# A graph layer's gathers: a second tile of every even block becomes column copies, and the sums are added up in PSUM

## Chip, core and metric

One core of a Trainium2 chip runs the whole program. The time is that of the device, in microseconds (us), the median of three runs. Engines: TensorE (PE; PEld is its weight load), VectorE (DVE), ScalarE (ACT), GpSimd (POOL), SyncE (SP).

## What is computed

`n = 12500` nodes with rows `x` of 128 floats, 212500 edges sorted by `dst`, each with a row of 128 floats:

```python
msg    = relu(concat(x[src], edge_attr) @ W_msg + b_msg)
summed = segment_sum(msg, dst, n);  counts = segment_sum(1, dst, n)
h = concat(x, summed / max(counts, 1)) @ W_upd + b_upd
h = (h - mean(h)) * rsqrt(var(h) + eps) * gamma + beta
out = layernorm(x + relu(h + x))
```

## The kernel before

At first TensorE makes y = x @ W_msg[0:128] + b_msg for all nodes, and stores it in DRAM as `y_rows`. `x` stays in SBUF, transposed (`x_all`, nodes along the free dimension). Then the edges go by in 104 blocks of 2048: 16 tiles of 128 edges, in 4 groups (s = 0 to 3) of 4 tiles. Blocks 6 to 101 run in a hardware loop of 24 passes with four blocks in each; even blocks are half 0, odd ones half 1.

For each tile but the last of a block, POOL gathers 128 rows of `y_rows` with an indirect DMA (L520) into `rows`, a ring of 8 groups, which is two blocks. Tile 15 of a block isn't gathered: its 128 columns of x are copied within SBUF, one by one, to `turned_x`, 64 by DVE (L1000) and 64 by ACT (L436), 16 each behind every group of the block before, and TensorE multiplies them (L624). A copy takes its place from a register; 16 registers are loaded from the block's list (`column_at`) by one instruction ahead of each 16 copies.

A group goes through the engines in this order:

- PE `edge_products` (L622): edges @ W_msg[128:256] into a PSUM bank of its own, `zp[s]`
- DVE: `msg = zp + rows` (L1035), once the rows are there
- ACT: relu on `msg` (L447), then its column copies; in groups 2 and 3 first a square root for the node update (L424), which waits for DVE
- PE `sum_group` (L630, L634): the messages and ones times a one-hot of 48 nodes, made by DVE (L859), into one of two banks
- DVE `accumulate` (L872): these 48 + 48 columns are added to `ring` in SBUF at an address from a register. The four addresses of a block are loaded at its head.

PE's order in a block is: products of group s, then sums of group s - 1, and behind those of s = 2 the three products (L653 to L655) of the node update of the block two before. A node update has 120 nodes and 13 steps on DVE: `first` (in group 1, carry over the columns that belong to the next 120 nodes), `second` (group 2), `third` and `fourth` (group 3), with two means and variances (L909, L914), two roots on ACT, and a clearing of the used segment (L968). All engines take their instructions in program order.

## Time and profile before

| | us |
|---|---|
| median of 3 runs | 2001.32 (2001.31 to 2002.0) |
| the profiled execution, its own time | 2006.81 |
| its span, first to last instruction | 2005.0 |
| POOL busy | 1501.9 (75%) |
| PE busy | 1594.3 (80%) |
| DVE busy | 1396.6 (70%) |
| ACT busy | 946.0 (47%) |
| mean granted TensorE clock | 0.612 of full speed |

The page was read from its chain of work that ended last and its costliest groups; then the waits of each engine in a stretch, and the instructions in order of time. Busy time leaves out register loads, branches and waits, so an engine's idle time is not all free: what is put down to "issue" is time in which nothing that the profile shows was waited for.

### The profile page before, as it was taken

What the parts mean: (1) busy time and instruction counts of PE and PEld (TensorE: products, weight loads), DVE (VectorE), ACT (ScalarE), POOL (GpSimd) and SP (SyncE); (2) the same over time, 40 slices, a digit from 0 to 9 for tenths busy, and PEclk for the clock granted to TensorE, in tenths of its full rate; (3) what the DMA queues carried; (4) which work ended last, traced back from release to release, by engine and by line L of the source; (5) the groups of instructions that cost most, each with busy time, mean ns of one, the idle gap of its engine ahead of it and who ended that gap; (6) DMA issues with size and microseconds to landing.
All of it is one profiled execution on the core that took longest, in us unless ns stands there. A gap on an engine that the chain in (4) does not pass through costs nothing.

```text
span 2005.0 us, 45381 instructions
## 1 busy us (share of the span) xinstructions
PE 1594.3 (80%) x9490; PEld 1549.3 (77%) x9490; DVE 1396.6 (70%) x9280; ACT 946.0 (47%) x6845; POOL 1501.9 (75%) x1575
## 2 busy tenths in 40 slices
PE   6989767777879777878878779878777887788776
PEld 5879767777878777878878779777777877788776
DVE  4467777767767667767767767667667667767674
ACT  1235555445455454454445444545545544545541
POOL 7777777777777777777777777777777777777773
PEclk8965677766555666555556655556666556556565
DMA  9744344434434334344344344343343343343341
GB/s 295 237 140 124 107 127 126 124 106 127 125 106 127 120 109 126 108 123 126 105 126 124 105 128 122 106 127 123 106 128 122 107 127 109 122 127 115 114 123 42
DMA packets 127598, 250.11 MB, mean 125 GB/s; under 512 B 46056, under 2 KB 85282, under 8 KB 113890
## 3 DMA queue, kind: packets, MB, share of 16 engines
q1 hardware_dynamic: 75337, 141.59, 21.3%
q0 software_dynamic: 50048, 102.60, 19.0%
q10 hardware_dynamic: 1921, 3.43, 0.6%
q14 instruction: 280, 2.29, 0.4%
q8 instruction: 12, 0.20, 0.0%
HBM read 234.43 MB, written 13.06 MB: 123 GB/s over the span
## 4 chain that ended last, share of the span: by engine, by line
POOL 72%; issue 23%; PE 2%; DVE 1%; DMA 1%; ACT 0%; POOLq 0%; SPq 0%; DVEq 0%
POOL rows L520 72%; PE banks L598 1%; DMA acc<-xT 1%; DVE acc L772 0%; DMA y_rows<-acc 0%; PE banks L624 0%; PE banks L622 0%; DMA rows<-y_rows,src_idx 0%; PE banks L609 0%; DVE most L788 0%; DVE least L786 0%; PE banks L653 0%; PE banks L630 0%; ACT rows L419 0%; DVE stats L909 0%
## 5 line engine op out<-in xcount | busy, mean ns | idle before, releaser
L520 POOL DMA_INDIRECT rows<-y_rows,src_idx x1468 | 1406.6, 958 | 447.7 <-issue 447.7
L630 PEld LDWEIGHTS banks<-onehot,msg 128*128 128x128 f32 x3328 | 667.4, 297 | 416.4 <-issue 273.7
L630 PE MATMUL banks<-onehot,msg 128*128 128x48 f32 x3328 | 684.0, 372 | 374.4 <-ACT msg L447 367.6
L622 PE MATMUL banks<-wm,edge_buf 128*128 128x128 f32 x3328 | 756.0, 397 | 0.0
L436 ACT ACTIVATE acc<-acc 128x4 uint8 x6208 | 633.4, 190 | 218.6 <-issue 215.6
L622 PEld LDWEIGHTS banks<-wm,edge_buf 128*128 128x128 f32 x3328 | 659.9, 293 | 0.0
L1000 DVE COPY acc<-acc 128x4 uint8 x6208 | 505.3, 197 | 183.6 <-issue 183.4
L447 ACT ACTIVATE msg<-msg 128x512 f32<-128x512 f32 x416 | 258.9, 622 | 278.0 <-DVE msg L1035 243.4
L1035 DVE TENSOR_TENSOR msg<-banks,rows 128x512 f32<-128x512 f32 x404 | 277.3, 686 | 149.8 <-DMA rows<-y_rows,src_idx 126.6
L424 ACT ACTIVATE stdev<-moments,eps 120x1 f32<-120x1 f32 (+1 forms) x206 | 60.7, 294 | 511.3 <-DVE moments L914 508.1
L859 DVE TENSOR_TENSOR onehot<-iota_f,dst_rel 128x192 f32<-128x192 f32 x416 | 146.4, 352 | 109.9 <-issue 106.1
L634 PEld LDWEIGHTS banks<-onehot,ones 128*128 128x128 bf16 x1664 | 161.1, 150 | 0.0
L634 PE MATMUL banks<-onehot,ones 128*128 128x48 bf16 x1664 | 138.3, 211 | 0.0
L872 DVE TENSOR_TENSOR acc<-acc,banks 128x96 f32 x416 | 103.5, 249 | 19.2 <-PE banks L634 16.2
L653 PE MATMUL banks<-wu,xT_buf 128*120 128x128 f32 x204 | 77.4, 483 | 0.0
L654 PE MATMUL banks<-wu,acc 128*120 128x128 f32 x210 | 66.3, 420 | 0.0
L909 DVE BATCH_NORM_STATS2 stats<-hid 120x6 f32<-120x128 f32 x204 | 60.0, 294 | 7.1
L520 POOL DMA_INDIRECT rows<-y_rows,first_idx x48 | 47.6, 992 | 14.9 <-issue 14.9
L920 DVE RECIPROCAL rstd<-stdev 120x1 f32<-120x1 f32 (+1 forms) x206 | 32.6, 158 | 37.3 <-ACT stdev L424 36.9
L624 PE MATMUL banks<-wm,acc 128*128 128x128 f32 x194 | 56.6, 391 | 0.0
L654 PEld LDWEIGHTS banks<-wu,acc 128*120 128x120 f32 x210 | 56.1, 322 | 0.0
L655 PEld LDWEIGHTS banks<-ident,acc 128*120 128x120 f32 x210 | 56.1, 322 | 0.0
(90 smaller groups left out, 721.4 us busy)
## 6 DMA issues: line engine op xcount, KB each, us to landing
edge_buf<-edgesT SPq DMA_DIRECT2D x104, 1024.0 KB
rows<-y_rows,src_idx POOLq DMA_INDIRECT x1468
acc<-xT SPq DMA_DIRECT2D x25, 256.0 KB, 6.5
y_rows<-acc SPq DMA_DIRECT2D x25, 256.0 KB, 5.2
xT_buf<-xT SPq DMA_DIRECT2D x102, 60.0 KB
x_buf<-x_rows SPq DMA_DIRECT2D x102, 60.0 KB
out<-out_buf SPq DMA_DIRECT2D x102, 60.0 KB
acc<-columns_of_blocks SPq DMA_DIRECT2D x97, 0.5 KB
```

What stands on the lines that cost most here:

```text
L436: ins = act.activation(x_bytes[:, 4 * to:4 * to + 4], x_bytes[:, bass.ds(value - COLUMN_BASE, 4)], ACT.Copy)
L447: act.activation(msg[:, s, :], msg[:, s, :], ACT.Relu).then_inc(relu_done, 1)
L520: pool.indirect_dma_start(into[:, j * F:(j + 1) * F], None, table, bass.IndirectOffsetOnAxis(ap=indices[:, tile:tile + 1].bitcast(U32), ax ...
L622: last = pe.matmul(z, edges[:, tile * P:(tile + 1) * P], wm[:, 1, :], start=True, stop=x_cols is None)
L630: pe.matmul(bank_sum, msg[:, s, j * F:(j + 1) * F], hot[:, j, :], start=(first and j == 0), stop=(final and j == GROUP - 1), skip_group_ch ...
L634: last = pe.matmul(bank_count, ones[:, :], hot[:, j, :].bitcast(BF16)[:, 1::2], start=(first and j == 0), stop=(final and j == GROUP - 1), ...
L653: pe.matmul(own, x_t(t), wu[:, 0, :], start=True, stop=True, skip_group_check=True)
L654: pe.matmul(summed, total(t), wu[:, 1, :], start=True, stop=True, skip_group_check=True)
L859: dve.tensor_tensor(onehot[:, s, :, :], iota_f[:, 0:WINDOW].unsqueeze(1).to_broadcast([P, GROUP, WINDOW]), dst_rel[:, b, s, :].unsqueeze(2 ...
L872: dve.tensor_tensor(ring[:, :, bass.ds(base, WINDOW)], ring[:, :, bass.ds(base, WINDOW)], sums[:, s % 2, 0:2 * WINDOW].rearrange("p (a w) ...
L1000: ins = dve.tensor_copy(x_bytes[:, 4 * to:4 * to + 4], x_bytes[:, bass.ds(value - COLUMN_BASE, 4)])
L1035: dve.tensor_tensor(msg[:, s, :], zp[:, s, :], rows[:, slot, :], ALU.add).then_inc(added[slot], 1)
```

## The change

- `COLUMN_TILES = (2, 1)`: even blocks leave two tiles out of the gather, odd blocks one as before. In an odd block DVE copies 28 columns and ACT 36 behind each group, each in two parts (16 and 12, 20 and 16); in an even block DVE 16, 16, 12, 12 and ACT 20, 20, 16, 16. The registers of a part are loaded right behind the copies of the part before, the first part's at the head of the block, and the lists start at a multiple of 64 bytes within `acc`, not at an odd multiple of 32.
- `sum_group` adds its products to one of four PSUM banks, one for 120 nodes, at addresses from registers that PE loads (four for a block), with no start flag. The products of the ones have 32 output rows, not 128. `accumulate` and its ring are gone. ACT copies a finished bank to `seg_sums` behind the relu of group 1 (`copy_segment`); DVE clears the bank in `third`.
- One one-hot instruction for a block. A node update has 12 steps; `first` moved to group 2, and `fourth` behind group 0 of the next block.
- The last blocks, the first ones and the fallback that follows `violation` are adapted.

```diff
-COLUMN_TILE = TILES - 1
-DVE_COLUMNS = 64
-ACT_COLUMNS = P - DVE_COLUMNS
+BANK = 512
+COLUMN_TILES = (2, 1)
+MOST_TILES = max(COLUMN_TILES)
+FIRST_COLUMN_TILE = TILES - MOST_TILES
+COLUMNS = MOST_TILES * P
+DVE_CHUNKS = (((16, 12),) * 4, ((16,), (16,), (12,), (12,)))
+ACT_CHUNKS = (((20, 16),) * 4, ((20,), (20,), (16,), (16,)))
+FIRST_COLUMN = tuple(COLUMNS - P * tiles for tiles in COLUMN_TILES)
+ACT_FIRST = tuple(FIRST_COLUMN[half] + sum(map(sum, DVE_CHUNKS[half])) for half in range(2))
+DVE_PARTS = tuple(sum(map(len, DVE_CHUNKS[half])) for half in range(2))
+ACT_PARTS = tuple(sum(map(len, ACT_CHUNKS[half])) for half in range(2))
+COUNTED = 32
...
-        STEPS = 13
+        STEPS = 12
...
+                    blocks_copied = i + half - LISTED // 2
+                    sp.wait_ge(dve_columns[1 - half], DVE_PARTS[1 - half] * blocks_copied + 1)
+                    sp.wait_ge(act_columns[1 - half], ACT_PARTS[1 - half] * blocks_copied + 1)
                     column_list(b + 1, 1 - half)
...
+            def copy_segment(i, half, bank, before):
                 b = block_of(i, half)
+                act.wait_ge(sums_ready, GROUPS * b)
+                if before:
+                    act.wait_ge(upd_step, STEPS * (b - 3) + 1)
+                act.activation(seg_sums[:, half, :, :].rearrange("p a n -> p (a n)"), banks[:, bank, 0:2 * SEG], ACT.Copy)\
+                   .then_inc(seg_copied, 1)
+            def relu(i, half, updates=True, ahead=False, listed=False, bank=None, before=True):
+                b = block_of(i, half)
+                slot = 1 - half
+                at = ACT_FIRST[slot]
+                chunks = ACT_CHUNKS[slot]
                 if ahead:
-                    act.wait_ge(columns_in[1 - half], 16 * (i + half - LISTED // 2 + 1))
+                    values = load_columns(slot, at, chunks[0][0])
                 for s in range(GROUPS):
 
+                    if s == GROUPS - 1 and listed:
+                        act.wait_ge(columns_in[half], 16 * (i + 2 - LISTED // 2))
                     act.wait_ge(added[GROUPS * half + s], i + 1)
                     act.activation(msg[:, s, :], msg[:, s, :], ACT.Relu).then_inc(relu_done, 1)
+                    if s == 1 and updates:
+                        copy_segment(i, half, bank, before)
                     if s >= 2 and updates:
                         square_root(b - LAG, s - 2)
                     if ahead:
-                        columns(i, half, s)
+                        following = chunks[s][1:] + (chunks[s + 1][:1] if s + 1 < GROUPS else ())
+                        for k, many in enumerate(chunks[s]):
+                            copy_columns(slot, at, values)
+                            at += many
+                            if k < len(following):
+                                values = load_columns(slot, at, following[k])
...
-                        tiles = min(tiles, GROUP - 1)
+                        tiles = min(tiles, GROUP - COLUMN_TILES[b % 2])
...
+            def load_places(first, groups):
+                return register_values(mybir.EngineType.PE, places[0:1, bass.ds(1 + first, groups)],
+                                       0, (SEGMENTS - 1) * BANK + NT - 1)
+            def sum_group(group, s, half, place):
                 pe.wait_ge(relu_done, group + 1)
-                pe.wait_ge(onehot_ready, group + 1)
-                if not first:
-                    pe.wait_ge(acc_done, group - 1)
-                window_sums(sums[:, bank, 0:WINDOW], sums[:, bank, WINDOW:2 * WINDOW], s, onehot[:, s, :, :])\
-                    .then_inc(sums_ready, 1)
+                for j in range(GROUP):
+                    pe.matmul(seg_places[:, bass.ds(place, WINDOW)], msg[:, s, j * F:(j + 1) * F],
+                              onehot[:, half, GROUP * s + j, :], start=False, stop=(j == GROUP - 1), skip_group_check=True)
+                for j in range(GROUP):
+                    last = pe.matmul(seg_places[0:COUNTED, bass.ds(place + SEG, WINDOW)], ones[:, 0:COUNTED],
+                                     onehot[:, half, GROUP * s + j, :].bitcast(BF16)[:, 1::2],
+                                     start=False, stop=(j == GROUP - 1), skip_group_check=True)
+                last.then_inc(sums_ready, 1)
...
+                block_places = load_places(GROUPS * b - 1, GROUPS)
...
-                    sum_group(group - 1, (s - 1) % GROUPS)
+                                  turned=turned_x[:, half, :] if turned else None, column_tiles=COLUMN_TILES[half]).then_inc(z_ready, 1)
+                    if s == 1:
+                        pe.wait_ge(onehot_ready, b + 1)
+                        pe.wait_ge(seg_zeroed, SEGMENTS if zeroed is not None else b + SEGMENTS - 2)
+                    sum_group(group - 1, (s - 1) % GROUPS, half if s else 1 - half, block_places[s])
...
+                    dve.wait_ge(sums_ready, GROUPS * (b - 1))
+                dve.tensor_tensor(onehot[:, half, :, :],
+                                  iota_f[:, 0:WINDOW].unsqueeze(1).to_broadcast([P, TILES, WINDOW]),
+                                  dst_rel[:, b, :, :].rearrange("p g j -> p (g j)").unsqueeze(2)
+                                  .to_broadcast([P, TILES, WINDOW]), ALU.is_equal).then_inc(onehot_ready, 1)
+            def zero_segments(first, past):
+                for k in range(first, past):
+                    dve.memset(segs[:, k, 0:2 * SEG], 0.0).then_inc(seg_zeroed, 1)
...
+            def run_block(i, half, early=False, updates=True, before=True, stores=True, listed=False, ahead=False,
+                          final=False, bank=None):
                 b = block_of(i, half)
+                slot_next = 1 - half
                 if updates:
-                    first, second, third, fourth = update_tile(b - LAG, half, [segment(seg), segment(seg + 1)],
-                                                               stats_ready[2 * half:2 * half + 2], i)
-                bases = bases_of(GROUPS * b - 1, GROUPS)
+                    def roll():
+                        dve.wait_ge(seg_copied, b - LAG + 1)
+                        if not before:
+                            return dve.nop()
+                        return add_overflow(seg_sums[:, half, :, :], seg_sums[:, 1 - half, :, :])
+                    first, second, third, _ = update_tile(b - LAG, half, bank, roll, stats_ready[2 * half:2 * half + 2], i,
+                                                          zeroed=bank - 4)
+                if updates and before:
+                    _, _, _, fourth = update_tile(b - LAG - 1, 1 - half, bank, None,
+                                                  stats_ready[2 * (1 - half):2 * (1 - half) + 2], i + half - 1,
+                                                  done_before=STEPS - 2)
+                at = FIRST_COLUMN[slot_next]
+                chunks = DVE_CHUNKS[slot_next]
+                make_onehot(i, half)
+                if ahead:
+                    values = load_columns(slot_next, at, chunks[0][0])
                 for s in range(GROUPS):
                     group = GROUPS * b + s
                     slot = GROUPS * half + s
-                    make_onehot(i, half, s)
-                    if s == 1 and updates:
-                        dve.wait_ge(acc_done, GROUPS * b)
+                    if s == 2 and updates:
                         first()
+                    if s == GROUPS - 1 and listed:
+                        dve.wait_ge(columns_in[half], 16 * (i + 2 - LISTED // 2))
+                    dve.wait_ge(sums_ready, GROUPS * (b - 1) + s + 1)
                     dve.wait_ge(z_ready, group + 1)
                     if not early:
 
                         blocks_before = i - 2 + half
                         tiles = tiles_with_edges(group) if final else GROUP
-                        if listed or s < GROUPS - 1:
+                        if b_is_listed(i) or s < GROUPS - 1:
                             tiles_before = GROUP * blocks_before
                         else:
-                            tiles_before = GROUP * (1 + half) + (GROUP - 1) * (i - LISTED // 2)
-                            tiles = min(tiles, GROUP - 1)
+                            tiles_before = GROUP * (1 + half) + (GROUP - COLUMN_TILES[half]) * (i - LISTED // 2)
+                            tiles = min(tiles, GROUP - COLUMN_TILES[half])
                         dve.wait_ge(gathered[slot], 16 * (tiles_before + tiles))
-                    if ahead and s == 0:
-                        dve.wait_ge(columns_in[1 - half], 16 * (i + half - LISTED // 2 + 1))
                     if early:
                         early_messages(slot, s)
                     else:
                         dve.tensor_tensor(msg[:, s, :], zp[:, s, :], rows[:, slot, :], ALU.add).then_inc(added[slot], 1)
                     if ahead:
-                        columns(i, half, s)
-                    if s == 1 and updates:
-                        dve.wait_ge(upd_step, STEPS * (b - LAG) + 1)
-                    accumulate(group - 1, (s - 1) % GROUPS, bases[s])
+                        following = chunks[s][1:] + (chunks[s + 1][:1] if s + 1 < GROUPS else ())
+                        for k, many in enumerate(chunks[s]):
+                            copy_columns(slot_next, at, values)
+                            at += many
+                            if k < len(following):
+                                values = load_columns(slot_next, at, following[k])
+                    if s == 0 and updates and before:
+                        if stores:
+                            fourth(out_stored[1 - half], 16 * (i + half - 2))
+                        else:
+                            fourth()
                     if s == 2 and updates:
                         if early:
                             dve.wait_ge(consts_in, 16 * 4)
                         second(node_in[half], 32 * i)
                     if s == 3 and updates:
                         third()
```

## Rows read from the trace of the kernel before

**Rows 1.** The page: chain that ended last by engine, and three of the costliest groups

```profile
POOL 72%; issue 23%; PE 2%; DVE 1%; DMA 1%; ACT 0%; POOLq 0%; SPq 0%; DVEq 0%
...
L520 POOL DMA_INDIRECT rows<-y_rows,src_idx x1468 | 1406.6, 958 | 447.7 <-issue 447.7
...
L436 ACT ACTIVATE acc<-acc 128x4 uint8 x6208 | 633.4, 190 | 218.6 <-issue 215.6
...
L1000 DVE COPY acc<-acc 128x4 uint8 x6208 | 505.3, 197 | 183.6 <-issue 183.4
```

**Rows 2.** Waits, 218 to 290 us: waited for, us in total, times, longest

```profile
DVE msg L1035 <- PE banks L624: 1.9, 4, 0.6
...
DVE rstd L920 <- ACT stdev L424: 1.1, 3, 0.4
```

**Rows 3.** Waits, 1000 to 1076 us

```profile
DVE msg L1035 <- DMA rows<-y_rows,src_idx: 4.9, 3, 2.4
```

**Rows 4.** One block in order of time: start, us, engine, instruction, idle before

```profile
237.72 0.18 DVE L914 BATCH_NORM_AGGREGATE moments<-stats 120x2 f32<-120x6 f32 x1
237.94 0.29 ACT L424 ACTIVATE stdev<-moments,eps 120x1 f32<-120x1 f32 x1 [2.29 <-DVE moments L914]
...
239.01 1.63 ACT L436 ACTIVATE acc<-acc 128x4 uint8 x16 [0.78 <-issue]
239.24 0.36 DVE L859 TENSOR_TENSOR onehot<-iota_f,dst_rel 128x192 f32<-128x192 f32 x1 [0.32 <-issue]
239.53 0.69 DVE L1035 TENSOR_TENSOR msg<-banks,rows 128x512 f32<-128x512 f32 x1
...
240.55 0.61 ACT L447 ACTIVATE msg<-msg 128x512 f32<-128x512 f32 x1
...
240.84 1.24 DVE L1000 COPY acc<-acc 128x4 uint8 x16 [0.62 <-issue]
241.29 1.94 PE L630 MATMUL banks<-onehot,msg 128*128 128x48 f32 x8 [3.36 <-ACT msg L447]
...
241.99 0.24 DVE L872 TENSOR_TENSOR acc<-acc,banks 128x96 f32 x1
...
242.15 0.35 DVE L859 TENSOR_TENSOR onehot<-iota_f,dst_rel 128x192 f32<-128x192 f32 x1
...
249.93 0.63 PE L624 MATMUL banks<-wm,acc 128*128 128x128 f32 x2
250.36 1.10 PE L630 MATMUL banks<-onehot,msg 128*128 128x48 f32 x8
250.71 0.69 DVE L1035 TENSOR_TENSOR msg<-banks,rows 128x512 f32<-128x512 f32 x1 [0.57 <-PE banks L624]
...
251.89 1.24 DVE L1000 COPY acc<-acc 128x4 uint8 x16 [0.49 <-issue]
...
255.10 0.18 DVE L914 BATCH_NORM_AGGREGATE moments<-stats 120x2 f32<-120x6 f32 x1
...
256.60 0.36 DVE L859 TENSOR_TENSOR onehot<-iota_f,dst_rel 128x192 f32<-128x192 f32 x1 [0.36 <-issue]
```

**Rows 5.** In order of time at ends of the loop's passes, DVE and ACT

```profile
222.04 0.40 DVE L859 TENSOR_TENSOR onehot<-iota_f,dst_rel 128x192 f32<-128x192 f32 x1 [4.00 <-issue]
...
294.18 0.36 DVE L859 TENSOR_TENSOR onehot<-iota_f,dst_rel 128x192 f32<-128x192 f32 x1 [3.46 <-issue]
...
665.01 1.63 ACT L436 ACTIVATE acc<-acc 128x4 uint8 x16 [0.78 <-issue]
...
669.85 0.63 ACT L447 ACTIVATE msg<-msg 128x512 f32<-128x512 f32 x1 [3.21 <-DVE msg L1035]
...
1953.75 0.36 DVE L859 TENSOR_TENSOR onehot<-iota_f,dst_rel 128x192 f32<-128x192 f32 x1 [0.22 <-issue]
...
1979.80 0.95 POOL L520 DMA_INDIRECT rows<-y_rows,src_idx  x1 [0.31 <-issue]
```

**Rows 6.** Busy us (x) of PE, PEld, DVE, ACT, POOL; PE clock; DMA share; GB/s

```profile
240.00:250.00 10.00, 8.71 (x47) 8.71 (x48) 8.28 (x65) 5.84 (x43) 7.55 (x9) 0.52 0.26 72
```

More of the change, by code:

```diff
@@ L84, in graph_layer @@
     SEG = NT + WINDOW
+    assert all(ACT_FIRST[half] + sum(map(sum, ACT_CHUNKS[half])) == COLUMNS for half in range(2))
+    assert 2 * SEG <= BANK and 2 * F + 1 <= 2 * SEG
     assert (NB - 2 - LISTED) % QUAD == 0 and LISTED % 2 == 0
@@ L715, in _ @@
             pe.wait_ge(column_f_made, 1)
-            pe.matmul(hp[0:NB, 0, 0:P], column_f, ident[:, :], start=True, stop=True,
-                      skip_group_check=True).then_inc(columns_turned, 1)
-            run_block(2, 0, seg=segment(2))
-            run_block(2, 1, seg=segment(3))
+            for c in range(MOST_TILES):
+                last = pe.matmul(banks[0:NB, c, 0:P], column_f[:, c, :], ident[:, :], start=True, stop=True,
+                                 skip_group_check=True)
@@ L896, in update_steps @@
                 x_t, xb, r, done = (v[0:NT, :, :] for v in (x_t, xb, r, done))
-                own = hp[0:NT, parts, 0:tiles * F].rearrange("p (t f) -> p t f", f=F)
-                if tiles == 1:
-                    summed = hp[0:NT, parts, F:2 * F].rearrange("p (t f) -> p t f", f=F)
-                    counted = hp[0:NT, parts, 2 * F:2 * F + 1]
-                else:
-                    summed = hp[0:NT, 1, 0:tiles * F].rearrange("p (t f) -> p t f", f=F)
-                    counted = hp[0:NT, 0, REST * F:REST * F + tiles]
+                own, summed = (banks[0:NT, bank:bank + tiles, k * F:(k + 1) * F] for k in range(2))
+                counted = banks[0:NT, bank:bank + tiles, 2 * F]
                 def moments_of(which):
@@ L1003, in run_block, with add_overflow @@
[L1003 to L1004 removed]
+                ins.then_inc(dve_columns[slot], 1)
+            def add_overflow(onto, seg):
+                return dve.tensor_tensor(onto[:, :, 0:WINDOW], onto[:, :, 0:WINDOW], seg[:, :, NT:SEG], ALU.add)
+            def run_block(i, half, early=False, updates=True, before=True, stores=True, listed=False, ahead=False,
+                          final=False, bank=None):
@@ L1141, in _ @@
                     t = m - 1
-                    first, second, third, fourth = update_tile(t + UPDATES, 0, [], g_stats, m, t * NT)
+                    first, second, third, fourth = update_tile(
+                        t + UPDATES, 0, 6, lambda: dve.tensor_copy(sums_now[:, :, :], acc[:, :, bass.ds(t * NT, NT)]),
+                        g_stats, m)
                     first()
```

278 lines of the change are left out of this document (125 added, 153 removed).

## The prediction

> **What bounds the kernel now.** I read the page's chain first [rows 1]: 72% of the span is GpSimd (POOL) gathering rows and 23% the gap between two gathers, so one gather costs 0.958 + 447.7/1468 = 1.26 us and a block of 15 costs 18.9 us. All of POOL's idle time at gathers is put down to issue, none to a buffer, up to the last gather at 1979.8 us. Nothing else is needed to explain the pace, but it says nothing about who is next. For that I read the waits of one pass of the loop (four blocks, a "quad" below) early and one late. Late, VectorE (DVE) loses 4.9 us of a quad waiting for gathered rows [rows 3]. Early, when the rows were already there, that wait is absent [rows 2], and the quad still took 294.18 - 222.04 = 72.1 us, against (1953.75 - 294.18)/22 = 75.4 later [rows 5]. So the other engines could do a quad in about 72 us, 3 us less than POOL needs. That is all the room the change has on DVE, ScalarE (ACT) and TensorE together, unless it also takes work off them.
>
> The third view is the timeline of one block of the early, unwaiting stretch [rows 4]. T is the start of the last aggregate of a node update; T is 237.72 and the next is 255.10, 17.38 apart. The reader is to see one dependency in it: aggregate, square root on ACT (+0.22), ACT's 16 column copies of group 3 (+1.29), and only then the relu of the next block's group 0 at 240.55 (T + 2.83). DVE's add was done at 240.2; ACT was still in its copies. From this relu on, TensorE goes through its fixed order: sums of group 0, edge products of 2, sums of 1, update, edge products of 3, and DVE can add group 3 only after them, at 250.71, 10.16 later, having waited 0.57. From that add to the next T are 4.39. 2.83 + 10.16 + 4.39 = 17.38: this path, not only DVE's own work, sets the block.
>
> **The change, part by part.**
> *Gathers.* Blocks 6, 8, ... 102 give up one more gather: 49 x 1.26 = 62 us. POOL then needs 73.3 us a quad (58 gathers).
>
> *DVE.* From one-hot to one-hot the block took 239.24 to 256.60 = 17.36 us. I take out what goes: 64 copies at 0.072 (1.15 us for 16) = 4.61; four idle times at register loads, 183.6 us/388 loads = 0.47 each [rows 1], 1.88; four accumulations at 0.16 = 0.64; the 0.36 wait for the root, because the last two steps of an update move behind the next block's first add; the 0.36 of the load of addresses ahead of the one-hot, which goes to TensorE; the 0.57 TensorE wait; and four one-hots at 0.29 become one of 768 elements. By the durations of 192 elements (0.36) and 512 (0.69), 1.03 ns an element, that one takes about 0.88: 0.28 less. Left: 8.7 us. The memsets and the carry add stay at one a block. An odd block copies for the next even one: 112 copies, 8.06 us, and seven register loads that are not behind the one-hot. It takes 16.8 + 7x us, where x is what a load adds.
>
> *x.* A load of 16 registers holds the sequencer some 1.07 us (root at 237.94, copies at 239.01). In the kernel before it runs beside a 0.69 add; now it follows 0.2 us copies, of which some are still queued. So x lies between 0 (wholly beside the queued copies) and 1.07 - 0.19 = 0.88. The nearest rows are the mean idle times at a load, 0.47 on DVE and 218.6/388 = 0.56 on ACT. Half of DVE's loads now have 12 registers, so I take 0.38. Aligned lists may save some of it; no row shows how much.
> The Trainium skill (TensorE: Matmul & The Clock Gate, Engine queue depths) says that ScalarE and VectorE hold eight queued instructions in strict order. By that, as an estimate, eight ACT copies (0.77 us) hide all but 0.30 of a load and eight DVE copies all but about 0.46, and the quad worked out below would be 81.0 instead of 80.2; no row here shows the queue's depth.
>
> *ACT and TensorE in an even block.* This is where I expect the loss. At the end of an odd block ACT now copies 36 columns behind the root, in two parts, and loads the next block's list before the relu of group 0: 0.42 + 36 x 0.096 + 2x = 3.9 + 2x after T, 4.7 instead of 2.83. From this relu to the add of group 3: 10.16, plus one more product pair on gathered columns, 0.43 (249.93 to 250.36): 10.6. From that add to the next T: 4.39 less the load (0.49), four copies (0.29) and the accumulation (0.16) = 3.4. The even block takes 17.9 + 2x. DVE alone would do it in 8.7 + 56 x 0.072 + 3x = 12.7 + 3x: it waits some 5 us, mostly for TensorE. The new ScalarE copy of the sums out of PSUM (336 elements, under the relu's 0.61 for 512) stands behind relu 1 and is done about T + 8.4, before the products of group 2 (T + 9): hidden, and late only if TensorE gets faster. TensorE's new load of four addresses stands at the head of a block, ahead of 3.36 us in which it is idle (before 241.29), and costs nothing; if that idle time went, some 0.4.
>
> *The loop's end.* Both engines stop 3 us or more at it: ACT 669.85 - 665.01 - 1.54 = 3.30, DVE 3.46 and 4.00 idle instead of 0.36 [rows 5]. After it the list load (1.07) now stands before the relu. On the path it adds 3.3 + 1.07 - x = 4.0 a quad.
>
> *SyncE.* The column list of block b+1 is fetched behind the store of a tile that is now finished one group later, about 4 us into block b-1, and is first wanted at group 3, 10 us or more into it. The list of 1 KB is covered by that; if it were not, its wait would fall on the add and relu of group 3.
>
> *Sum.* Odd 16.8 + 7x and even 17.9 + 2x, twice, and 4.0: 73.4 + 18x a quad. With x = 0.38, 80.2 us. Against the kernel before: 22 quads at 75.4 lose 4.8 each, 106; the two first ones (72) lose 8 each, 16; block 5, which copies 256 columns, loses 2; the last two blocks, without copies and with rows waiting, give back 3; together +121. The sum is a difference, taken in one execution of 2006.8 us (span 2005.0, the rest outside it); the median of the runs is 2001.3, 5.5 less, and I add it to that: 2122 us.
>
> **Rivals.**
> 1. *POOL stays the bound.* Place: the register loads and the relu of group 0. If x is near 0 the quad is 73.4, no more than POOL's 73.3, and all 62 us are kept: 1939 us. For it: loads are aligned, are issued ahead of a wait, and accumulation leaves DVE. Against: with x = 0 the path of the even block is already 17.9. The point where it decides is x = (75.4 - 73.4)/18 = 0.11; above it the kernel is slower. Chance 0.18.
> 2. *TensorE runs the path at full clock.* Its part of the even block would shrink from 10.6 to about 5.9 us; then the ScalarE copy of the sums and DVE's update decide and the block is about 16, the quad 2 x (19.4 + 16) + 4.0 = 74.8: about 1990 us. For it: more products, denser. Against: between 240 and 250 us TensorE is busy 8.71 of 10 us and is granted 0.52, which is the 1.2 GHz level [rows 6]; the 2.4 GHz level came only at the very end of this stretch, after the path. Chance 0.12, some of it within 0.2% of no change.
> The Trainium skill (TensorE: Matmul & The Clock Gate, Why this matters for your kernels) says that keeping TensorE busy without a break releases the throttle; by that rule this rival would be the likelier. The trace does not bear it out here: row 240 to 250 is nearly without a break and at half clock.
> 3. *Loads are worse than their rows.* With x from 0.5 to 0.88 the quad is 82.4 to 89.2: 2173 us and more. For it: a load directly behind small copies is in no row. Against: some run-ahead of the sequencer. Chance 0.06.
> 4. *Nothing moves.* Gain and path cancel at x about 0.11, or the path is shorter than I have it by 2 us: 2001 us. Chance 0.04.
> My own case, 2050 to 2173 us, has 0.60.
>
> **How the numbers follow.** What is told from no change is 0.2%, 4 us. Of the second rival's 0.12, 0.09 lie below no change, 0.01 within and 0.02 above it. Slower: 0.60 + 0.06 + 0.02 = 0.68. Same: 0.04 + 0.01 = 0.05. Faster: 0.18 + 0.09 = 0.27. The cases of both signs are far apart, so the range has to span them: 1938 (POOL the bound) to 2175 (x = 0.5). It leaves out the worst loads. The likeliest case alone has 2050 to 2173.
>
> **What would show it.** POOL would have 1419 gathers from the full list at the same 0.96 us, but with waits of several us each pair of blocks, released by DVE's add, and a smaller share of the chain. DVE's wait for gathered rows would be gone from the steady stretch, and a wait of 4 to 5 us for TensorE would stand ahead of the adds of group 2 and 3 of every even block. ACT's relu of group 0 would start about 4.7 us after the last aggregate of an odd block. The quads, counted between two loop ends, would be 80 us. I am wrong if POOL still issues without a gap, if the load in the middle of the copies shows an idle time under 0.1 us, or if the granted clock is 1.0 through the even block's products of groups 2 and 3.

## The result, and the profile of the changed kernel

The changed kernel takes 2081.7 us (median of 4 runs, 2077.0 to 2084.7); the kernel before, in the same measurement, 2001.7. The ratio is 1.039, with an interval of 1.037 to 1.042: slower by 3.9%. Forecast were 2122 us and slower. The profiled execution took 2080.5 us, its span 2078.6.

Of the page of the kernel after, the chain by engine and the groups that answer to [rows 1] (busy us, mean ns | idle before, what ended it):

```profile
DVE 41%; PE 31%; ACT 11%; issue 11%; DVEq 3%; ACTq 2%; DMA 1%; SPq 0%
...
L550 POOL DMA_INDIRECT rows<-y_rows,src_idx x1419 | 1369.6, 965 | 533.7 <-issue 406.9
L442 ACT ACTIVATE acc<-acc 128x4 uint8 x10512 | 1048.6, 190 | 0.0
...
L1013 DVE COPY acc<-acc 128x4 uint8 x8176 | 676.1, 196 | 14.2 <-issue 5.7
```

POOL was 72% of the chain and is gone from it. It has its 49 gathers less, at 0.965 us, but its idle time has grown from 447.7 to 533.7 us. The engines that copy columns and TensorE now make up the chain. ACT's loads no longer cost idle time between copies: 0.0 us, where there were 218.6.

The waits of two passes of the loop (1000 to 1160 us; us in total, times, longest) answer to [rows 2, 3]:

```profile
POOL rows L550 <- DVE msg L1065: 12.2, 8, 4.5
...
DVE acc L1017 <- ACT acc L452: 6.0, 4, 1.7
DVE msg L1065 <- PE banks L654: 5.2, 4, 1.3
DVE inv L960 <- PE banks L692: 4.7, 4, 1.2
DVE msg L1065 <- PE banks L652: 4.4, 5, 1.0
```

The wait for gathered rows [rows 3] has gone, and GpSimd now waits for DVE's add to free a buffer. The three waits for TensorE and the one for ACT's copy of the sums add up to 20.3 us, 5.1 for each of the four even blocks. Of these 5.1, 2.4 stand ahead of the adds.

Then one pair, an odd block's groups 2 and 3 and the even block behind it, in order of time (start, us, engine, instruction, idle before). It answers to [rows 4]:

```profile
1047.89 0.29 ACT L432 ACTIVATE stdev<-moments,eps 120x1 f32<-120x1 f32 x1 [2.55 <-DVE moments L944]
...
1048.10 3.62 ACT L442 ACTIVATE acc<-acc 128x4 uint8 x36
1051.95 0.63 ACT L467 ACTIVATE msg<-msg 128x512 f32<-128x512 f32 x1 [0.24 <-issue]
1052.52 0.18 DVE L944 BATCH_NORM_AGGREGATE moments<-stats 120x2 f32<-120x6 f32 x1
...
1052.73 0.29 ACT L432 ACTIVATE stdev<-moments,eps 120x1 f32<-120x1 f32 x1 [0.15 <-DVE moments L944]
...
1052.93 3.58 ACT L442 ACTIVATE acc<-acc 128x4 uint8 x36
1054.19 0.69 DVE L1065 TENSOR_TENSOR msg<-banks,rows 128x512 f32<-128x512 f32 x1 [0.47 <-issue]
...
1056.76 0.63 ACT L467 ACTIVATE msg<-msg 128x512 f32<-128x512 f32 x1 [0.25 <-issue]
...
1060.49 0.26 DVE L1017 TENSOR_TENSOR acc<-acc 128x96 f32<-128x96 f32 x1 [1.65 <-ACT acc L452]
1061.80 0.69 DVE L1065 TENSOR_TENSOR msg<-banks,rows 128x512 f32<-128x512 f32 x1 [1.04 <-PE banks L652]
...
1067.80 0.69 DVE L1065 TENSOR_TENSOR msg<-banks,rows 128x512 f32<-128x512 f32 x1 [1.26 <-PE banks L654]
...
1071.12 0.18 DVE L944 BATCH_NORM_AGGREGATE moments<-stats 120x2 f32<-120x6 f32 x1
```

The links of the forecast's path are all there, but its head is not quite the one that the forecast named. T, the start of the last aggregate of the update, is 1052.52. ACT waited only 0.15 us for this aggregate: since the root of group 2 at 1047.89, for which it had waited 2.55 us, it had worked nearly without a break, through 36 copies and the relu of group 3. DVE's add of group 0 is done at 1054.88, but ACT has root and 36 copies before it, and the relu starts at T + 4.24. From it to the add of group 3 are 11.04 us, from there to the next T 3.32; together 18.60. The 11.04 us are 0.44 more than the forecast's 10.6, and TensorE has them. In the changed kernel its sums of group 0 (L677), their counts (L681) and the next edge products begin at

```profile
1057.53 1.94 PE L677 MATMUL banks<-acc,msg 128*128 128x48 f32 x8 [0.59 <-ACT msg L467]
1059.40 0.35 PE L681 MATMUL banks<-acc,ones 128*32 128x48 bf16 x4
1059.68 2.08 PE L652 MATMUL banks<-wm,edge_buf 128*128 128x128 f32 x8
```

and in the kernel before, behind the sums of 241.29 [rows 4], at

```profile
243.03 0.36 PE L634 MATMUL banks<-onehot,ones 128*128 128x48 bf16 x4
243.22 2.06 PE L622 MATMUL banks<-wm,edge_buf 128*128 128x128 f32 x8
```

Eight sums take 1.87 us to the next start instead of 1.74, and four counts 0.28 instead of 0.19: 0.22 us a group, 0.44 for groups 0 and 1. With the extra pair, 10.16 + 0.43 + 0.44 = 11.03. Which part of the new products costs this is taken up at no_counts.

At a loop's end it looks like this:

```profile
1012.22 0.18 DVE L944 BATCH_NORM_AGGREGATE moments<-stats 120x2 f32<-120x6 f32 x1
...
1015.46 0.96 DVE L907 TENSOR_TENSOR acc<-iota_f,dst_rel 128x768 f32<-128x768 f32 x1 [3.06 <-issue]
...
1019.18 0.63 ACT L467 ACTIVATE msg<-msg 128x512 f32<-128x512 f32 x1 [2.97 <-issue]
...
1033.50 0.18 DVE L944 BATCH_NORM_AGGREGATE moments<-stats 120x2 f32<-120x6 f32 x1
```

There the relu starts at T + 6.96 and the block takes 21.28, 2.68 more. The same aggregates give 19.02 and 19.54 for the two odd blocks (1033.50 to 1052.52, 1071.12 to 1090.66): a quad is 78.4 us, against 75.4 before [rows 5]. DVE shows 3.06 us of idle put down to issue and ACT 2.97. In the 9 us from 1011 to 1020 the DMA queue that carries instructions (q14) moved five packets, in the 28 us from 1022 to 1050 two. The Trainium skill (Runtime: NRT & Kernel Launch, Instruction fetch mechanics) says that a taken branch whose target is not in the sequencer's small window of code must wait for a fetch; the idle times and the packets agree with it, though no row ties a stop to a packet.

TensorE in that even block (busy us (x) of PE, PEld, DVE, ACT, POOL; PE clock; DMA share; GB/s), beside [rows 6]:

```profile
1056.00:1062.00 6.00, 5.41 (x28) 4.95 (x28) 2.95 (x25) 5.56 (x47) 4.48 (x6) 0.50 0.30 85
1062.00:1068.00 6.00, 6.00 (x35) 5.84 (x34) 3.35 (x21) 2.40 (x19) 4.48 (x6) 0.55 0.15 46
1068.00:1071.00 3.00, 3.00 (x31) 2.80 (x31) 2.86 (x19) 1.03 (x6) 2.39 (x3) 1.00 0.69 224
```

It is busy 11.41 of the 12 us in which the path runs through it, at 0.50 to 0.55 (the 1.2 GHz level). The 2.4 GHz level comes just behind the add of group 3, too late to help.

### The profile page after: what moved, and what is told of

The parts are those of the page before. It is cut to its first block, busy times and chain, and to the rows that moved or that the text cites. A ratio compares the mean times of both kernels' runs of the same rounds, so it can differ in the third digit from the quotient of the medians.

```text
span 2078.6 us, 50974 instructions
## 1 busy us (share of the span) xinstructions
PE 1644.4 (79%) x9590; PEld 1537.8 (74%) x9591; DVE 1461.3 (70%) x10524; ACT 1378.8 (66%) x11251; POOL 1464.8 (70%) x1526
## 4 chain that ended last, share of the span: by engine, by line
DVE 41%; PE 31%; ACT 11%; issue 11%; DVEq 3%; ACTq 2%; DMA 1%; SPq 0%
DVE acc L1013 19%; PE banks L677 11%; PE banks L652 11%; ACT acc L442 8%; DVE msg L1065 8%; PE banks L654 3%; DVE acc L907 2%; ACT msg L467 2%; PE banks L690 2%; ACTq L309 2%; DVE hid L979 2%; PE banks L681 2%; DVE banks L914 2%; DVEq L309 2%; DVE stats L939 2%
## 5 line engine op out<-in xcount | busy, mean ns | idle before, releaser
L550 POOL DMA_INDIRECT rows<-y_rows,src_idx x1419 | 1369.6, 965 | 533.7 <-issue 406.9
L442 ACT ACTIVATE acc<-acc 128x4 uint8 x10512 | 1048.6, 190 | 0.0
L677 PE MATMUL banks<-acc,msg 128*128 128x48 f32 x3328 | 649.7, 358 | 397.2 <-ACT msg L467 396.2
L677 PEld LDWEIGHTS banks<-acc,msg 128*128 128x128 f32 x3328 | 628.3, 281 | 444.4 <-issue 444.4
L1013 DVE COPY acc<-acc 128x4 uint8 x8176 | 676.1, 196 | 14.2 <-issue 5.7
L652 PEld LDWEIGHTS banks<-wm,edge_buf 128*128 128x128 f32 x3328 | 624.5, 277 | 19.7 <-issue 2.6
L467 ACT ACTIVATE msg<-msg 128x512 f32<-128x512 f32 x416 | 261.9, 629 | 211.2 <-issue 117.9
L907 DVE TENSOR_TENSOR acc<-iota_f,dst_rel 128x768 f32<-128x768 f32 x104 | 100.0, 961 | 73.9 <-issue 53.5
L681 PE MATMUL banks<-acc,ones 128*32 128x48 bf16 x1664 | 132.8, 207 | 0.0
L681 PEld LDWEIGHTS banks<-acc,ones 128*32 128x32 bf16 x1664 | 79.6, 106 | 32.0
L1017 DVE TENSOR_TENSOR acc<-acc 128x96 f32<-128x96 f32 x104 | 27.2, 261 | 101.3 <-ACT acc L452 78.8
L654 PEld LDWEIGHTS banks<-wm,acc 128*128 128x128 f32 x292 | 79.7, 333 | 0.0
L550 POOL DMA_INDIRECT rows<-y_rows,first_idx x48 | 47.7, 993 | 16.8 <-issue 16.8
```

The source lines that it names most:

```text
L442: ins = act.activation(x_bytes[:, 4 * to:4 * to + 4], x_bytes[:, bass.ds(value - COLUMN_BASE, 4)], ACT.Copy)
L467: act.activation(msg[:, s, :], msg[:, s, :], ACT.Relu).then_inc(relu_done, 1)
L550: pool.indirect_dma_start(into[:, j * F:(j + 1) * F], None, table, bass.IndirectOffsetOnAxis(ap=indices[:, tile:tile + 1].bitcast(U32), ax ...
L652: last = pe.matmul(z, edges[:, tile * P:(tile + 1) * P], wm[:, 1, :], start=True, stop=x_cols is None)
L654: last = pe.matmul(z, x_cols, wm[:, 0, :], start=False, stop=True)
L677: pe.matmul(seg_places[:, bass.ds(place, WINDOW)], msg[:, s, j * F:(j + 1) * F], onehot[:, half, GROUP * s + j, :], start=False, stop=(j = ...
```

## The experiments

All ratios are to the kernel before, run beside it on the same chip, with their 95% intervals.

**root_last: ACT's copies ahead of the square root.** The root only has to be there for DVE's `rstd`; the copies ahead of it let the next relu start earlier.

```diff
-                    if s >= 2 and updates:
-                        square_root(b - LAG, s - 2)
                     if ahead:
...
                                 values = load_columns(slot, at, following[k])
+                    if s >= 2 and updates:
+                        square_root(b - LAG, s - 2)
```

> ScalarE makes its column copies ahead of the square root in groups 2 and 3, where the changed kernel makes them behind it; nothing else is altered. Path theory (aggregate, root, 36 copies, relu of group 0, TensorE's order): the copies then run while VectorE is still in the update, and the relu of group 0 starts about 2 us behind the last aggregate of an odd block (with the loop's end 5.5) instead of 4.2 to 7.0; a quad falls from 78.5 to about 74.7 us, the kernel from 2081 to about 1990 us. Work theory (ScalarE and VectorE have simply too many copies to do): the order of the same instructions changes nothing, 2075 to 2085 us.

Measured: 1.0034 [1.0017, 1.0051], 2002.2 us, four blocks in 75.15 us. The same work in the same amounts, in another order on one engine, takes back nearly all of the 3.9%. Its gain lies in the even blocks: these take 16.8 us, and 19.7 at a loop's end, where the changed kernel has 18.6 and 21.3. The odd blocks take 19.4 us in the mean, where they took 19.3. So in the even blocks it was the order on the path and not the amount of work that made the changed kernel slow; the odd blocks, which DVE's work fills (two_tiles, below), did not get shorter.

**root_last_s3 and root_last_s2: one group at a time.** The same edit for the root of group 3 alone, then for that of group 2 alone.

> As root_last, but in group 3 alone; in group 2 the 36 copies stay behind the root. Path theory, in detail: the root of group 2 waits for VectorE, its 36 copies then hold up the relu of group 3, so the copies of group 3 start about 3 us too late and end as late as before: only 0 to 20 us of the gain, 2060 to 2081 us. If it is the second root alone that matters, as the prediction had it, about 1990 us as root_last. Work theory: 2075 to 2085 us.

> ACT's copies ahead of the square root in group 2 only; the other half of the step that was made for group 3 alone (four blocks 77.4 us) and for both (75.15), where the changed kernel has 78.5. If the two halves simply add, group 2 is worth what is left, 77.4 - 75.15 = 2.2 us of four blocks: 76.3, ratio to the kernel before 1.015. If only both together open the path (the root of group 2 delayed in front of a later path that stays closed by group 3's), it is worth less than 1.1 us: ratio 1.027 or more. In the forecast only group 3's copies lay on the path; by it this kernel would be no faster than the changed one, 1.039.

Measured: group 3 alone 1.0276 [1.0251, 1.0300] and 77.4 us a quad; group 2 alone 1.0420 [1.0397, 1.0442], 78.5 us, no gain at all. Both together gain 3.4 us a quad, one alone 1.1 and 0. For group 3 alone the expectation was a gain of at most 20 us; by the two ratios it is 24. The order of time shows why; first group 2 alone (its relus are L467), at a loop's end:

```profile
1005.37 0.61 ACT L467 ACTIVATE msg<-msg 128x512 f32<-128x512 f32 x1
...
1009.13 0.29 ACT L432 ACTIVATE stdev<-moments,eps 120x1 f32<-120x1 f32 x1 [3.15 <-DVE moments L946]
...
1015.88 0.63 ACT L467 ACTIVATE msg<-msg 128x512 f32<-128x512 f32 x1 [2.97 <-issue]
```

The relu of group 3 is early, but then ACT stands 3.15 us waiting for the aggregate of group 3, and its copies are again behind the root. With group 3 alone, it is the other wait that remains:

```profile
1038.27 0.29 ACT L432 ACTIVATE stdev<-moments,eps 120x1 f32<-120x1 f32 x1 [2.64 <-DVE moments L946]
...
1038.47 3.60 ACT L442 ACTIVATE acc<-acc 128x4 uint8 x36
1042.31 0.63 ACT L467 ACTIVATE msg<-msg 128x512 f32<-128x512 f32 x1 [0.24 <-issue]
...
1046.77 0.63 ACT L467 ACTIVATE msg<-msg 128x512 f32<-128x512 f32 x1 [0.16 <-issue]
```

ACT waits 2.64 us for the aggregate of group 2 and then runs without a break to the relu of group 0: 36 copies, relu 3, 36 copies. Two waits of one engine stand in series, and the time won at one is spent at the other. So the halves don't add, and only both together open the path. The forecast had only the second of them.

**one_tile: the new structure, one column tile in every block.** Sums in PSUM, the new products and the new order stay; the columns are halved.

```diff
-COLUMN_TILES = (2, 1)
+COLUMN_TILES = (1, 1)
-DVE_CHUNKS = (((16, 12),) * 4, ((16,), (16,), (12,), (12,)))
-ACT_CHUNKS = (((20, 16),) * 4, ((20,), (20,), (16,), (16,)))
+DVE_CHUNKS = (((16,),) * 4, ((16,),) * 4)
+ACT_CHUNKS = (((16,),) * 4, ((16,),) * 4)
```

> The new structure (sums added up in PSUM at register addresses, one one-hot a block, loads ahead, the update's last steps moved) with one column tile in every block, as the kernel before has it. Path theory: a block needs about 16 us of the path, GpSimd with 15 gathers 18.9, so GpSimd is the bound again: 1998 to 2006 us, VectorE waits for gathered rows over 2 us a block. Rival, the new accumulation itself costs (register addresses, PSUM writes): slower than 2010 us.

Measured: 1.0071 [1.0054, 1.0088], 2011.4 us, POOL again 72% of the chain. The wait for gathered rows in 160 us:

```profile
DVE msg L1065 <- DMA rows<-y_rows,src_idx: 31.7, 18, 2.7
```

GpSimd bounds it, and DVE waits for it 31.7 us in 160, where it was 4.9 in 76 before [rows 3]. So the new structure does take work off DVE, as the forecast said, and most of the loss comes with the second tile. The time itself, 2011.4 us, lies outside the expected 1998 to 2006 and just inside what was expected if the new way of adding up cost time (over 2010), but the chain shows none of that: it is GpSimd's. The 0.7% over the kernel before are only partly accounted for: from one gather to the next were 1.266 us instead of 1.263 (0.2%).

**no_counts: without the products that count.** The four small products of each group (L681) are left out, so the means come out wrong.

```diff
-                for j in range(GROUP):
-
-                    last = pe.matmul(seg_places[0:COUNTED, bass.ds(place + SEG, WINDOW)], ones[:, 0:COUNTED],
-                                     onehot[:, half, GROUP * s + j, :].bitcast(BF16)[:, 1::2],
-                                     start=False, stop=(j == GROUP - 1), skip_group_check=True)
```

> The changed kernel without the products of the ones: the counts are left out, so the means are not the reference's. Path theory: two of the four groups of counts (0.27 us each at half clock) lie between the relu of group 0 and the add of group 3 in an even block, so 0.55 us of each even block, 26 us in all: about 2055 us. Work theory (VectorE and ScalarE full): 2081 us. TensorE full as a whole: 16 groups of 0.27 a quad, over 100 us: below 1985 us.

Measured: 1.0182 [1.0154, 1.0210], 76.7 us a quad instead of 78.5. TensorE's share of the path counts, but 1.1 us a quad were expected and 1.8 came. The relu of group 0 still starts at T + 4.24; from it to the add of group 3 are 10.21 us instead of 11.04 (1032.06 to 1042.27). The counts themselves, 0.28 us twice (1059.40 to 1059.68 in the changed kernel), are 0.56 of these 0.83. The rest is that the eight sums get out of the way sooner:

```profile
1032.83 1.93 PE L677 MATMUL banks<-acc,msg 128*128 128x48 f32 x8 [1.25 <-ACT msg L467]
1034.56 2.04 PE L652 MATMUL banks<-wm,edge_buf 128*128 128x128 f32 x8
```

They take 1.73 us to the next start, as the 1.74 of the kernel before, though they still go to PSUM at addresses from registers. The 1.87 us show only where the new counts stand behind them. So the 0.13 us can't be put down to the addresses of the sums alone; what about the new counts does (32 output rows instead of 128, or their own addresses) was not separated.

**loop_of_8: eight blocks in a pass.** It halves the number of loop ends.

```diff
-QUAD = 4
+QUAD = 8
...
-                    relu(LISTED // 2 + 2 * k + q // 2, q % 2, ahead=True, ...
+                    relu(LISTED // 2 + QUAD // 2 * k + q // 2, q % 2, ahead=True, ...
```

> The changed kernel with eight blocks in one pass of the hardware loop instead of four, nothing else. In the changed kernel the relu of group 0 started 6.96 us after the last aggregate at a loop's end, where 36 copies behind the root alone would put it at about 4.1: some 2.3 to 3 us of a loop end lie on the path; the forecast had 4.0. Twelve of the 24 ends go. If the loop end is on the path, the time falls by 12 x 2.3 to 12 x 4.0, 28 to 48 us: eight blocks take 154 to 155 us instead of 157, ratio to the kernel before 1.015 to 1.025. Rival: the stop of ACT and DVE comes from fetching their code, not from the branch, and a body twice as long pays it twice: ratio stays at 1.035 to 1.04.

Measured: 1.0170 [1.0146, 1.0194], eight blocks in 153.6 us instead of 156.9: 3.3 us for each end that is gone. That is more than the 2.68 us by which one block at an end is longer than another: the even blocks without an end take 18.4 us here instead of 18.6. Of the ends that are left:

```profile
1074.95 0.96 DVE L907 TENSOR_TENSOR acc<-iota_f,dst_rel 128x768 f32<-128x768 f32 x1 [3.03 <-issue]
1078.85 0.63 ACT L467 ACTIVATE msg<-msg 128x512 f32<-128x512 f32 x1 [3.12 <-issue]
```

The stop is as long with a body of twice the length; it is the price of an end and not of the code in it.

**root_last_loop_8: both steps.** 

> ACT's copies ahead of the square root in groups 2 and 3, and eight blocks in a pass. With the copies moved alone a quad took 75.15 us, and GpSimd needs 73.3. If what is left is the loop end on the path, eight blocks take 150.3 less 2 to 3.5, and GpSimd's 146.6 is the floor: 147 to 148.5 us, 1961 to 1980 us in all, ratio to the kernel before 0.98 to 0.99, the first version that is faster than both. If a GpSimd that is nearly without waits is what holds the 75.15 (gathers slower than 1.26 us each, as with one column tile in every block), nothing changes: ratio 1.00 to 1.005.

Measured: 0.9753 [0.9737, 0.9769], 1956.3 us against 2006.0: faster than both kernels. Eight blocks take 146.9 us. Its chain and gathers, and an odd block's end with the even block's start:

```profile
POOL 74%; issue 24%; DVE 1%; DMA 1%; PE 0%; POOLq 0%; ACT 0%; SPq 0%; DVEq 0%
...
L550 POOL DMA_INDIRECT rows<-y_rows,src_idx x1419 | 1370.6, 966 | 432.5 <-issue 432.5
```

```profile
1061.49 0.29 ACT L432 ACTIVATE stdev<-moments,eps 120x1 f32<-120x1 f32 x1 [0.26 <-issue]
...
1062.21 3.58 ACT L442 ACTIVATE acc<-acc 128x4 uint8 x36
...
1065.13 0.18 DVE L944 BATCH_NORM_AGGREGATE moments<-stats 120x2 f32<-120x6 f32 x1
...
1067.53 0.63 ACT L467 ACTIVATE msg<-msg 128x512 f32<-128x512 f32 x1 [1.56 <-DVE msg L1065]
```

The 36 copies now start 2.9 us ahead of T (1065.13); the relu of group 0 starts at T + 2.40 and waits for DVE's add, no longer for copies. GpSimd is the bound again with no wait for a buffer, 116 gathers at 1.27 us for eight blocks. That is rival 1 of the forecast, reached by another way.

**before_both_steps: the same two steps on the kernel before.** 

> The kernel before the change, with ACT's copies ahead of the square root in groups 2 and 3 and eight blocks in a pass: the two steps that took the changed kernel to a ratio of 0.975. It asks whether they are worth anything without the change. If GpSimd bounds the kernel before, at 60 gathers x 1.26 us = 75.6 us for four blocks, they give nothing but what GpSimd itself waits at a loop's end: ratio 0.995 to 1.002. Rival: part of the 75.4 us is the path, met anew at each loop's end (its share is 3 us less than GpSimd's by the early stretch): ratio 0.97 to 0.99, and the change itself would be worth little even with the two steps.

Measured: 0.9983 [0.9972, 0.9994], with POOL 72% of its chain as before. The steps are worth 0.2% where GpSimd is the bound. With both steps in either kernel, the change is worth 1956.3/2006.0 against 0.9983, 2.3%.

**shift_loop_8: more columns to ACT.**

```diff
-DVE_CHUNKS = (((16, 12),) * 4, ((16,), (16,), (12,), (12,)))
-ACT_CHUNKS = (((20, 16),) * 4, ((20,), (20,), (16,), (16,)))
+DVE_CHUNKS = (((12, 12),) * 4, ((12,),) * 4)
+ACT_CHUNKS = (((20, 20),) * 4, ((20,),) * 4)
```

> The kernel with the copies ahead of the root and eight blocks in a pass, and besides 16 of DVE's 112 copies for an even block given to ACT (96 on DVE, 160 on ACT; 48 and 80 for an odd block). In the odd block, which no engine but DVE fills, it takes 16 x 0.072 = 1.2 us and one to two parts of load off DVE's work. If DVE's own work in the odd block still counts, eight blocks fall by up to 4 x 1.2 = 4.8 us against the kernel without the shift, down to GpSimd's 146.6: about 1950 us, ratio 0.97 to 0.98. If GpSimd already sets the pace there, the two have one time within 0.3%. If the copies that ACT gets land on the path ahead of the relu of group 0 (5 more behind group 3 in the odd block, 0.4 us a pair of blocks), it is up to 1% slower than without the shift.

Measured: 0.9948 [0.9931, 0.9966], 2% slower than without the shift; none of the three expectations. ACT is 44% of the chain, and in an odd block it has no slack left:

```profile
1006.77 0.63 ACT L467 ACTIVATE msg<-msg 128x512 f32<-128x512 f32 x1 [0.26 <-issue]
...
1009.83 2.01 ACT L442 ACTIVATE acc<-acc 128x4 uint8 x20 [0.19 <-issue]
1012.02 0.63 ACT L467 ACTIVATE msg<-msg 128x512 f32<-128x512 f32 x1 [0.18 <-issue]
```

A group with 36 copies took ACT 4.63 us (1040.08 to 1044.71 in the changed kernel); with 40 it takes 5.25. Of the 0.62 us more, 0.38 are the four copies (0.096 each) and 0.19 the idle time that a second load of 20 registers leaves. From the relu of group 0 of this odd block to that of the next block are 20.5 us (1001.80 to 1022.27), where an odd block has 19.4. So ACT enters the even block late: its relu of group 0 starts at T + 3.15 and the block takes 17.5 us, where without the shift it was T + 2.40 and 16.4 to 16.8.

**two_tiles: two column tiles in every block**, with both steps (COLUMN_TILES (2, 2), the parts of the odd block for both).

> The kernel with the copies ahead of the root and eight blocks in a pass, with two column tiles for every block instead of two and one. GpSimd then needs 56 x 1.27 = 71.1 us for four blocks instead of 73.7. But every block has the DVE work of an odd one, which took 19.0 us from aggregate to aggregate in the changed kernel (1033.50 to 1052.52): eight blocks at 19.0, and a loop end of 2.3 to 3, are 154 to 155 us: ratio 1.015 to 1.025 to the kernel before, DVE the bound. If that block was long only for its path and not for DVE's work, the eight take 142 to 147: ratio 0.95 to 0.975.

Measured: 1.0549 [1.0525, 1.0574], eight blocks in 159.7 us, DVE 60% of the chain. DVE bounds it, as the first theory said, but its number was too low. Blocks without a loop's end take 19.5 us in the mean and not 19.0. The 19.0 was one odd block of the changed kernel, and the other took 19.54; and the idle times at loads are longer (ahead of `rstd` of group 0 0.62 us in the mean, where the changed kernel had 0.43). Why they grow was not tested.

**list_off_32 and dve_loads_twice: what a register load costs.** The first moves the lists by 32 bytes. The second cuts each of DVE's parts in two:

```diff
-DVE_CHUNKS = (((16, 12),) * 4, ((16,), (16,), (12,), (12,)))
+DVE_CHUNKS = (((8, 8, 6, 6),) * 4, ((8, 8), (8, 8), (6, 6), (6, 6)))
```

> The changed kernel with its column lists starting 32 bytes further on, nothing else: it asks what the alignment of the register loads is worth. If alignment matters by even 0.1 us a load, 18 loads on the path of a quad cost 1.8 us more, 40 us in all: ratio to the kernel before 1.055 or more. If the price of a load is set by the number of registers alone, the ratio stays at that of the changed kernel, 1.035 to 1.042. I expect the second.

> The changed kernel with each of DVE's parts of 16 and 12 columns cut in two (8 and 8, 6 and 6): the same copies and registers, 12 loads of DVE in an odd block... where there were 8, and 16 in the other, counted by the block copied for: twice as many in every block. It asks what the number of loads costs. The forecast gave a load x = 0.38 us whatever its size; by that an odd block takes 7 x 0.38 = 2.7 us more, a quad 5.3 us or more, ratio 1.10. If what a load adds goes by its registers less what the queued copies hide, half a load behind six or eight copies adds next to nothing: ratio 1.03 to 1.045.

Measured: 1.0372 [1.0351, 1.0393] for the first, no effect. The second is far outside both expectations: 1.1535 [1.1488, 1.1581], a quad of 87.7 us. DVE's idle time between copies rose from 14.2 to 278.0 us:

```profile
L1013 DVE COPY acc<-acc 128x4 uint8 x8176 | 732.8, 189 | 278.0 <-issue 264.5
```

The load has a row of its own (L309, ns min/median/max); three of this kernel, of 8 registers at 144 bytes into the list, of 6 at 176 and of 6 at 200:

```profile
L309 DVEq TENSOR_LOAD <-acc x1: 597/597/597, 1053.3 to 1053.3; - x1
...
L309 DVEq TENSOR_LOAD <-acc x1: 819/819/819, 1054.2 to 1054.2; - x1
...
L309 DVEq TENSOR_LOAD <-acc x1: 1418/1418/1418, 1055.2 to 1055.2; - x1
```

and two of the changed kernel, of 12 and of 16 registers:

```profile
L309 DVEq TENSOR_LOAD <-acc x1: 849/849/849, 1036.1 to 1036.1; - x1
```

```profile
L309 DVEq TENSOR_LOAD <-acc x1: 1099/1099/1099, 1037.3 to 1037.3; - x1
```

Beginning at multiples of 16 bytes, 8, 12 and 16 registers take 0.60, 0.85 and 1.10 us, 0.06 us a register. Six registers take more than eight, and six that begin at 200 bytes, no multiple of 16, take 1.42. Behind each of these DVE stands still for up to 1.1 us (1.09 us of issue at 1050.67, 1.08 at 1055.60 in the chain). An odd block has four such loads and an even block two. In the whole loop the loads of DVE in this kernel fall into these three lengths: 0.60 us where eight registers are loaded, and with six 0.82 us in one half of the cases and 1.42 in the other. So the price lay neither in the number of loads alone nor in the number of registers, but in how the sixes are cut and where they start, which this edit changed along with the number. The question that it was made for, what the number alone costs, stays open. It also shows what the aligned parts of the change avoid; the kernel before has 16 registers a load at multiples of 64 bytes into its list, at the same 1.10 us each on DVE, and had nothing to gain from it. The Trainium skill (DMA: Bandwidth & Descriptors, Latency and other measured facts) gives such a load a floor of about 600 ns. The 0.60 us of eight registers agrees; TensorE's load of four addresses has a median of 0.332 us in the changed kernel, so the measurement puts the floor lower.

## Why the forecast came out as it did

**The mechanism was right in the main.** The path of the forecast (aggregate, root, ACT's 36 copies, relu of group 0, TensorE's fixed order, add of group 3) is in the trace with each of its links, but the one wait that it named, ACT's for the last aggregate, is worth only 1.1 us a quad by itself (root_last_s3); root_last takes out both roots and gets the time back. Most signs named ahead came: 1419 gathers at 0.965 us, waits for DVE's add (12.2 us in two passes), no wait for gathered rows. Of the 4 to 5 us for TensorE ahead of the adds of groups 2 and 3 only 2.4 came there; with the wait for the update's products and the one for ACT they are 5.1.

**A sign of being wrong that came.** The forecast was to be wrong if the load in the middle of the copies showed an idle time under 0.1 us. It did: in the odd block from 1033.50, 0.00 us on ACT each time, and on DVE 0.00, 0.13, 0.07 and 0.08 (0.07 in the mean of the odd blocks). The loads of DVE behind the last copies of a group cost more: 0.34, 0.47 and 0.36 us ahead of the next instruction (1038.54, 1042.49, 1046.11). So one x for all loads, as the forecast had it, is not what a load costs; the odd block came out right because the sum of seven did.

**Step by step.** Odd block: 16.8 + 7x with x = 0.38 gave 19.5; measured 19.02 and 19.54. Even block: relu 0 at T + 4.7, then 10.6 and 3.4, 18.7 in all; measured 4.24, 11.04 and 3.32, 18.60. That this sum is right to 0.1 us is luck, as two errors cancel. ACT's loads behind 20 copies are nearly hidden, so x is about 0.17 there and not 0.38; and TensorE's part is 0.44 us longer, which the forecast had at nothing: it priced the new sums and counts as the old ones, and with the new counts both took longer to the next start. ScalarE's copy of the sums was taken as hidden (done at T + 8.4); it was done at about T + 7.9 and DVE waited 1.65 us for it (L1017), which cost nothing, as DVE then stood another 1.04 us for TensorE.

**The step that failed: the loop's end.** Forecast 4.0 us a quad, as 3.3 of stop and the part of the load (1.07 - x) that stands before the relu; measured 2.68 on the path of the even block. The load's share does not show: the relu comes 2.72 us later than without an end (6.96 against 4.24), less than ACT's own stop. Both engines stop at once, but only ACT's stop lies on the path. An end that was taken out gave back 3.3 us (loop_of_8), which is also less than 4.0. A quad is 78.4 us and not 80.2: 1.3 of the 1.8 us are this term, 0.4 the odd blocks and 0.1 the even ones. Over 24 quads 1.8 us are 43 us, and 2122 less 43 is 2079, beside 2081.7 measured.

**The missing link.** The forecast saw the copies of group 3 behind their root and not those of group 2 behind theirs, though ACT waited at both. For the total this changed nothing, as the path was read as a whole; for what to do about it, it would have mattered: the edit that the forecast's text suggests, group 3 alone, brings a third of the gain.

**The rivals.** POOL as the bound (1): not in this kernel; with the path shortened, yes. TensorE at full clock on the path (2): no, 0.50 and 0.55 in its 12 us. That the Trainium skill's rule on unbroken work (TensorE: Matmul & The Clock Gate, Why this matters for your kernels) would release the clock earlier, the trace again does not bear out: 11.41 of 12 us busy and half clock. Worse loads (3): not with these parts; dve_loads_twice shows that they exist.

## What to carry to other kernels

When the bounding engine gives up work, look at what the others do with theirs in order, not only in sum: here two roots, the second of which DVE read only 3.7 us later (1052.73 to 1056.44), stood each ahead of 36 copies, and together that cost 3.6%; the gathers given up came to light only when they and half the loop ends were gone. When an engine waits twice for another in one cycle, take both waits away before you judge either. Cut lists for register loads so that each part begins at a multiple of 16 bytes and fills whole stretches of 16 (only parts of six registers were tried against this), and count a loop's end at some 3 us on the path wherever no engine has slack for it.

## What the runs showed of the hardware that was not expected

Eight products added into PSUM at register addresses took 1.73 us to the next start with edge products behind them, no more than the 1.74 at fixed addresses; with four counts of 32 output rows behind them 1.87, all at half clock. A register load of 6 values took longer than one of 8 (0.82 against 0.60 us), and 1.42 us from an address that is no multiple of 16 bytes; DVE idled 1.09 us behind it. A loop's end stopped DVE and ACT 3.0 to 3.1 us, with four blocks in the body as with eight. ACT's copies (0.096 us) hid a load of 16 registers (1.02 us) behind 20 copies altogether; a load of 20 (1.26 us) left 0.17 to 0.19 us open. On DVE, whose copies take 0.07 us, a load of 12 behind 16 copies left 0.07 us open in the mean, and one of 16 behind 12 copies 0.34 to 0.47 in the odd block shown.
